# Gated cross-attention with an expert layer: TensorE's batch loop written out, attended output evicted in halves, and some work reordered

### Which function is being tuned?

```python
h = layernorm(x)                           # (8, 512, 512)
q = (layernorm(h) * g_norm) @ Wq         # 512 -> 1024
k, v = split(context @ Wkv)              # 384 -> 2 * 1024, plus one null row
attn = softmax(mask(q @ k.T))            # 16 heads, 512 x 78
y = layernorm((attn @ v) @ Wout) * g_out # 1024 -> 512
x1 = x + tanh(g_xattn) * y
out = x1 + tanh(g_ffn) * (layernorm(x1) @ W[idx] + b[idx])
```

### What was edited?

TensorE's program no longer has a loop: batches 2 to 6 are written out too. The other engines keep theirs. The attended output in the four banks is evicted in two halves, of two banks each, by ScalarE (high part) and VectorE (low part), and TensorE waits for one half before the scores and for the other at the start of the next slot. In expert slots two of the three matmuls of the projection's second tile come ahead of the wait for the expert's result and of the value products. On VectorE the transpose of the probabilities comes before the low part of x and before the row maximum. In the tail one low part of z moves to a later place, and GpSimd adds the biases after the powers.

```diff
-        def values_out():
+        def values_out(h):
-            return ps[:, SCORE:SCORE + 4, TAIL:N]
+            return ps[:, SCORE + 2 * h:SCORE + 2 * h + 2, TAIL:N].rearrange("p q (t n) -> p q t n", n=SQ)
...
-        def run(engine, slot, drain):
+        def run(engine, slot, drain, rolled=True):
-            for b in range(2):
+            for b in range(2 if rolled else B - 1):
                 for u in range(NU):
                     slot(b, u)
-            with engine.Fori(2, B - 1) as b:
-                for u in range(NU):
-                    slot(b, u)
+            if rolled:
+                with engine.Fori(2, B - 1) as b:
+                    for u in range(NU):
+                        slot(b, u)
...
# TensorE, slot
+                if yv:
+                    when(pe, s_o_lo, 2 * (g - 2))
...
+                ahead = 2 if ff else 0
...
                     rows_free(b, u, 1)
+                    project(u, 1, range(ahead))
...
-                        project(u, 1, (0,))
+                        project(u, 1, (ahead,))
                     weigh_values(vu)
                 if yv:
-                    project(u, 1, (1, 2))
+                    project(u, 1, range(ahead + 1, 3))
...
                 if pv:
-                    when(pe, s_o_lo, g - 1)
+                    when(pe, s_o_lo, 2 * (g - 2) + 1)
...
-            run(pe, slot, drain)
+            run(pe, slot, drain, rolled=False)
...
# ScalarE, attended_hi
+                for h in range(2):
+                    act.activation(by_quarter(output_of(u, 2)[0], h), values_out(h), ACT.Copy).then_inc(s_o_hi, 1)
...
# VectorE, attended_lo and slot
+                for h in range(2):
+                    when(dve, s_o_hi, 2 * (b * NU + u - 2) + h + 1)
+                    dve.tensor_tensor(by_quarter(lo, h), values_out(h), by_quarter(hi.bitcast(F32), h),
+                                      ALU.subtract).then_inc(s_o_lo, 1)
...
+                if zt is not None:
+                    z_lo(*zt, CROSS)
+                if pv:
+                    turn_prob(g - 2, u)
                 if xt is not None:
                     x_lo(b + 1, xt, CROSS)
-                if zt is not None:
-                    z_lo(*zt, CROSS)
                 if sv:
                     top(b, u)
-                if pv:
-                    turn_prob(g - 2, u)
...
# VectorE, tail
                 if t == 0:
+                    z_lo(B - 1, TT - 1, CROSS)
                     result(B - 1, 1, WORK, xin)
...
# GpSimd, drain and tail
+                    pool.wait_ge(s_prob, B * NU)
                     add_bias(B - 1, TT - 1)
...
-                if t:
-                    add_bias(B, t - 2)
-                    add_bias(B, t - 1)
                 z_power(B, t)
                 z_power(B, t + 1)
-            add_bias(B, 2)
-            add_bias(B, 3)
+            for t in range(TT):
+                add_bias(B, t)
```

More of the change, by code:

```diff
@@ L289, in output_of, with by_quarter @@
             return o_hi[:, i, :], o_lo[:, i, :]
-        def values_out():
-            return ps[:, SCORE:SCORE + 4, TAIL:N]
-        def by_quarter(ap):
-            return ap.rearrange("p (t q n) -> p q t n", q=P // SQ, n=SQ)
+        def values_out(h):
+            return ps[:, SCORE + 2 * h:SCORE + 2 * h + 2, TAIL:N].rearrange("p q (t n) -> p q t n", n=SQ)
+        def by_quarter(ap, h):
+            return ap.rearrange("p (t q n) -> p q t n", q=P // SQ, n=SQ)[:, 2 * h:2 * h + 2]
         def spread(ap):
@@ L716, in drain @@
                 g = B * NU + u
+                if u == 0:
+                    pe.wait_ge(s_o_lo, 2 * (g - 2))
                 if u == 1:
@@ L731, in drain @@
                     project(u, 3)
-                    pe.wait_ge(s_o_lo, g - 1)
+                    pe.wait_ge(s_o_lo, 2 * (g - 1))
                 else:
@@ L854, in attended_hi @@
                 when(act, s_pv_mm, g - 1)
-                act.activation(by_quarter(output_of(u, 2)[0]), values_out().rearrange("p q (t n) -> p q t n", n=SQ),
-                               ACT.Copy).then_inc(s_o_hi, 1)
+                for h in range(2):
+                    act.activation(by_quarter(output_of(u, 2)[0], h), values_out(h), ACT.Copy).then_inc(s_o_hi, 1)
             def slot(b, u):
@@ L1103, in attended_lo @@
             def attended_lo(b, u):
-                when(dve, s_o_hi, b * NU + u - 1)
                 hi, lo = output_of(u, 2)
-                dve.tensor_tensor(by_quarter(lo), values_out().rearrange("p q (t n) -> p q t n", n=SQ),
-                                  by_quarter(hi.bitcast(F32)), ALU.subtract).then_inc(s_o_lo, 1)
+                for h in range(2):
+                    when(dve, s_o_hi, 2 * (b * NU + u - 2) + h + 1)
+                    dve.tensor_tensor(by_quarter(lo, h), values_out(h), by_quarter(hi.bitcast(F32), h),
+                                      ALU.subtract).then_inc(s_o_lo, 1)
             def slot(b, u):
@@ L1121, in slot @@
                     unmask(b, u, 1)
+                if zt is not None:
+                    z_lo(*zt, CROSS)
+                if pv:
+                    turn_prob(g - 2, u)
                 if xt is not None:
                     x_lo(b + 1, xt, CROSS)
-                if zt is not None:
-                    z_lo(*zt, CROSS)
                 if sv:
                     top(b, u)
-                if pv:
-                    turn_prob(g - 2, u)
+                if not prev:
+                    late_stats, x_new = x_new, []
                 for t in x_new[:1]:
@@ L1147, in slot @@
                     attended_lo(b, u)
+                for t in late_stats if not prev else []:
+                    x_stats(b + 1, t)
                 if prev and u == 2:
@@ L1182, in drain @@
                     attended_lo(B, u)
-                if u == 2:
-                    z_lo(B - 1, TT - 1, CROSS)
             run(dve, slot, drain)
```

### Where does the old version spend its time?

How to read it: one execution, slowest core, us unless ns; L and a number is a source line. 1 busy time by engine, 2 the same in 40 slices (tenths; PEclk the granted TensorE clock), 3 DMA queues, 4 the chain that set the end, 5 groups by cost and what they waited for, 6 DMA issues and landing times.

```text
span 721.3 us, 18674 instructions
## 1 busy us (share of the span) xinstructions
PE 675.5 (94%) x7546; PEld 513.9 (71%) x7546; DVE 503.1 (70%) x991; ACT 247.2 (34%) x391; POOL 274.6 (38%) x311
## 2 busy tenths in 40 slices
PE   7998899999999979999799998999899999999986
PEld 6986677677777767777677776777677777777665
DVE  5845777687668856687567874687576875578773
ACT  6523342533235222342224331343224422323311
POOL 3102324335434434235342543334343454236432
PEclk9999999999999998999999998999999999999998
DMA  7992424211141210411114201402104001300211
GB/s 235 305 272 73 128 75 126 66 40 37 54 122 34 61 40 16 139 39 37 41 50 107 72 2 54 123 32 60 41 15 110 19 28 54 109 2 2 75 44 59
DMA packets 34775, 53.99 MB, mean 75 GB/s; under 512 B 12417, under 2 KB 12433, under 8 KB 34697
## 3 DMA queue, kind: packets, MB, share of 16 engines
q1 hardware_dynamic: 34309, 52.44, 24.1%
q0 software_dynamic: 384, 0.36, 0.2%
q10 hardware_dynamic: 4, 0.00, 0.0%
HBM read 39.35 MB, written 13.43 MB: 73 GB/s over the span
## 4 chain that ended last, share of the span: by engine, by line
PE 84%; DVE 7%; issue 4%; ACT 2%; DMA 1%; POOL 0%; DVEq 0%; SPq 0%; ACTq 0%
PE ps L635 24%; PE ps L522 14%; PE ps L524 14%; PE ps L523 13%; PE ps L613 8%; PE ps L586 6%; PE ps L592 3%; PE ps L528 3%; DVE row L1074 2%; ACT q_sb L873 1%; DMA stage<-in_L_xattn_Wkv 1%; DVE row L1045 1%; DVE s_sum L1091 1%; ACT prob L844 0%; DVE row L1038 0%
## 5 line engine op out<-in xcount | busy, mean ns | idle before, releaser
L1261 POOL TENSOR_TENSOR prob<-prob,s_top 128x624 f32<-128x624 f32 x64 | 79.0, 1234 | 233.9 <-DVE s_top L1086 233.9
L635 PE MATMUL ps<-wo_hi,o_hi 128*128 128x512 f32 x256 | 105.3, 411 | 15.3 <-DVE row L1074 6.8
L522 PE MATMUL ps<-xt_hi,wq_hi 128*128 (+1 forms) x256 | 108.3, 423 | 0.0
L635 PE MATMUL ps<-wo_hi,o_lo 128*128 128x512 f32 x256 | 107.6, 420 | 0.0
L635 PE MATMUL ps<-wo_lo,o_hi 128*128 128x512 f32 x256 | 101.4, 396 | 1.3 <-DVE o_lo L1106 0.7
L523 PE MATMUL ps<-xt_hi,wq_lo 128*128 (+1 forms) x256 | 102.5, 400 | 0.0
L524 PE MATMUL ps<-xt_lo,wq_hi 128*128 (+1 forms) x256 | 102.5, 400 | 0.0
L1307 POOL TENSOR_TENSOR prob<-prob,s_rcp 128x624 f32<-128x624 f32 x63 | 81.3, 1291 | 52.9 <-DVE s_rcp L1094 52.9
L873 ACT ACTIVATE q_sb<-ps 128x512 f32<-128x512 f32 x64 | 38.3, 599 | 165.3 <-PE ps L524 165.3
L1080 DVE TENSOR_TENSOR prob<-ps,mask_bias 128x312 f32<-128x312 f32 x128 | 55.8, 478 | 44.7 <-PE ps L586 44.1
L855 ACT ACTIVATE o_hi<-ps 128x512 fp32r<-128x512 f32 x64 | 38.3, 598 | 130.7 <-PE ps L613 130.7
(11 more groups left out here) (117 smaller groups left out, 1148.4 us busy)
## 6 DMA issues: line engine op xcount, KB each, us to landing
xin<-in_x SPq DMA_DIRECT2D x32, 256.0 KB, 2.8
v_sb<-v_dram SPq DMA_DIRECT2D x64, 128.0 KB
x_res<-in_x SPq DMA_DIRECT2D x8, 1024.0 KB, 5.7
out<-row SPq DMA_DIRECT2D x28, 256.0 KB, 2.0
stage<-in_L_xattn_Wkv SPq DMA_DIRECT2D x6, 512.0 KB, 6.0
k_dram<-k_st SPq DMA_DIRECT2D x8, 308.0 KB, 5.1
k_sb<-k_dram SPq DMA_DIRECT2D x16, 154.0 KB, 3.0
stage<-in_L_xattn_Wq SPq DMA_DIRECT2D x4, 512.0 KB, 5.8
```

The lines of the kernel that those rows point to most:

```text
L522: pe.matmul(out_ap, a_hi, b_hi, start=(first and n == 0), stop=False)
L635: mm = pe.matmul(ps[:, t, :], *pairs[n], start=(yu == 0 and n == 0), stop=(yu == NU - 1 and n == 2))
L1261: pool.tensor_tensor(prob[:, i, :, 0:JN], prob[:, i, :, 0:JN], spread(s_top[:]), ALU.subtract)\
```

### What were the times without the change?

| | |
|---|---|
| time, median of 3 runs (lowest, highest) | 716.15 us (716.13, 721.4) |
| the profiled execution, its span | 723.39 us, 721.3 us |
| mean granted clock of TensorE | 0.976 of full speed (2.4 GHz) |
| TensorE busy (matmul) | 675.5 us, 94% |
| VectorE busy | 503.1 us, 70% |
| GpSimd, ScalarE busy | 274.6 us, 247.2 us |
| the chain that ended last, by engine | TensorE 84%, VectorE 7%, issue 4% |
| eight projection matmuls in a row, on that chain | 2.06 us |

### What happened to the run time?

The edit saved 3.4% of the run time.

The changed kernel took 695.03 us (median; 692.99 to 695.77), the kernel before 718.77 us beside it: a ratio of 0.9664, with a 95% interval of 0.9608 to 0.972. Its profiled execution took 695.77 us, with a span of 693.7 us and a mean granted clock of 0.998, against 721.3 us and 0.976 before. Twelve executions of the kernel before, timed beside the experiments, took 715.11 to 722.38 us with mean clocks of 0.990 down to 0.976, so the traced execution of it is one of the longer ones.

The account below looks back on a forecast made before the run. TensorE was taken to bound the kernel (84% of the span's last-ending chain). 716 us less 18, 3 and 1 was given as 695 us, plus 2 us made 697 us, range 690 to 705 us.

Parts of the forecast that it names:

- the loop: TensorE's loop return between batches: writing the loop out removes idle gaps and low clock, about 18 us, all on the chain.
- the expert slots: Wait for the expert's result: two matmuls ahead cover 0.5 us, gaining some 3 us over seven slots 0, nothing elsewhere.
- the tail: End of the kernel, with its changed order: perhaps 1 us gained.
- 2 us of reserve: Added to the summed time because the profiled execution was longer than the timed ones and its gaps may be too.
- 13.7 us of pauses: TensorE idle four times before a batch's first transpose with nothing to wait for, 13.7 us in all; writing out removes it.
- 5 us of low clock: Matmul time lost to low clock after the four gaps: about half of four times 2.7 us, some 5 us.
- The other engines' returns: VectorE keeps its loop; its own return was taken to cost less than 0.87 us of idle that TensorE ended.
- The strongest counter-case: Hidden loop returns of VectorE, ScalarE and GpSimd each show 3 us, 28 results come 0.3 us later: near 713 us.

### Why was the prediction right?

The main cause of the gain is that TensorE's program no longer returns to the head of a loop. With the loop written out alone the kernel took 701.35 us against 719.14 us, 17.8 us less; with the loop put back into the changed kernel it took 712.51 us against 695.03 us, 17.5 us more. The whole change gained 718.77 - 695.03 = 23.7 us. The forecast was 697 us, from a sum of 18 us for the loop, 3 us for the expert slots (those in which TensorE also multiplies with the expert's matrix) and 1 us for the tail, plus 2 us of reserve. The sum has a slip: 716 less 18, 3 and 1 is 694 us, not 695 us. The gain without the reserve, 22 us, lies 1.7 us below the measured one.

- **The loop, forecast 18 us, measured 17.5 to 17.8 us.** The forecast had 13.7 us of pauses and 5 us of low clock behind them. The mechanism was right, and the traces show both parts. In the traced execution of the kernel before, the four slots behind a return (a slot is the work of one unit of two heads) took 17.32, 16.11, 17.06 and 16.07 us, and 11.16 to 11.22 us with the loop written out: 66.56 - 44.74 = 21.8 us. Of these 13.7 us were pauses, so about 8 us came from the clock, which was at 0.50 for 5.34 us after the first pause. What the forecast left out is that the pauses had also let VectorE catch up. Without them the next slot took about 11.58 us instead of 11.18 us, which gives back about 4 x 0.4 = 1.6 us. That execution, 723.39 us, was one of the longer ones; by the medians the clock's part is 17.8 - 13.7 + 1.6 = 5.7 us, if the pauses were as long in the others. So the 5 us were near, and it was partly luck that the term came out whole: more than 5 us of low clock and the 1.6 us given back made up for each other.
- **The cost goes by the return.** With two of the four returns left the kernel took 711.04 us, 8.1 us less than before, and had two unexplained pauses of 3.1 us; only the slots behind those two were long (15.86 and 16.90 us).
- **The other engines' returns stay hidden, as forecast.** The strongest counter-case was that VectorE, ScalarE and GpSimd, which keep their loops, would show returns of 3 us of their own. With TensorE's loop gone the slots at the return are 11.16 to 11.22 us, no longer than other expert slots.
- **The expert slots: the mechanism was right, and where the gain falls was missed.** The forecast was that the transpose, placed before the row maximum, makes the expert's result about 0.5 us later, that two matmuls ahead of the wait cover 0.5 us, and that only slots 0 gain, 3 us in seven of them. Counted from the eviction of the slot's queries, the result in slot 6 of batch 1 began 171.22 - 168.45 = 2.77 us after it in the kernel before and 170.89 - 167.74 = 3.15 us after it in the changed one: 0.38 us of delay. The low part of z, which comes first in that slot, began 2.2 us ahead of the eviction in both kernels, and the row maximum behind it 1.59 us ahead before and 0.68 us after; so the transpose makes the delay, and not the halved eviction. Slot 0 went from about 11.58 us (loop written out alone) to 11.14 us, 0.44 us of the forecast 0.5 us. But against the kernel before only batch 2 gained that (11.59 to 11.16 us); the forecast took it for typical, and behind the four returns slot 0 had 11.18 us already, because of the pauses. So in these four the gain only pays back the 1.6 us that the written-out loop had lost there. The other expert slots gained too, 11.18 to 11.07 us, where nothing was forecast. Without the matmuls ahead the expert slots took about 11.5 us and the kernel 706.67 us, 11.6 us more than the full change: they pay for a delay that the same change makes.
- **The tail, forecast 1 us, was mis-sized.** With the old order of the tail the kernel took 697.36 us, 2.3 us more than with the new one. GpSimd's bias additions no longer run beside two VectorE operations on the chain (1.79 and 1.70 us before, 0.81 and 0.73 us after). In the profiled execution of the old order the clock of one 5 us stretch of the tail was also only 0.66, so part of the 2.3 us may be the clock.

The errors are thus in sizes: 1.6 us given back behind the returns, which was not forecast, less than 3 us in slots 0 but something in the other expert slots, and the tail 2.3 us rather than 1 us. Everything besides the loop came to 701.35 - 695.03 = 6.3 us, where 4 us were forecast. What the halved eviction is worth was not tried by itself, and not all of the 6.3 us is traced to an edit.

The Trainium skill's page "TensorE: Matmul & The Clock Gate" (Part 1, The HAM clock gate) says that the array's clock has two levels, 1.2 and 2.4 GHz, chosen by how busy the engine has been. The trace agrees: 1.00 before the pause of 3.56 us, and 0.50 for 5.34 us after it.

### What carries over to other kernels?

On an engine that is busy without a break, look at the return of its hardware loop: an idle stretch with no releaser, once per iteration and before the first instruction of the body, was here time that writing the loop out gave back, together with the low clock behind it: 17.8 / 4, about 4.5 us a return. An engine with slack may keep its loop, as VectorE, ScalarE and GpSimd did here. When an order makes a shared result later, check that the engine that waits has other work to put ahead of the wait: here the kernel took 11.6 us more with that work put back behind the wait, all else the same.

### What did the runs show of the hardware?

- A return of TensorE's loop left it idle for 3.1 to 3.6 us, with the long body of a whole batch, while VectorE's return stayed within 0.56 us of idle time that TensorE ended. The Trainium skill's "Advanced Engine Details and Errata" (Sequencer and Instruction Queues, Control Flow Timing) gives a branch about 51 to 108 ns; the pause measured here is about thirty times the larger figure, so the branch by itself doesn't explain it. The traces point to the loading of instructions: in each of the four pauses one load of 0.02 MB on the instruction queue begins within 1 us of TensorE falling idle and another 0.5 to 1.6 us after it starts again, while elsewhere between 185 and 360 us such loads are 6 to 16 us apart. The whole kernel has 67 of them with four returns, 63 with two and 60 written out. That TensorE waits for these loads was not tried and is not shown.
- The low clock after a pause of nearly equal length lasted unequally long: in the 6 us behind the four pauses the mean granted clock was 0.55, 0.75, 0.55 and 0.74, and the slots there were 17.32, 16.11, 17.06 and 16.07 us, although the pauses were between 3.3 and 3.6 us.
- VectorE's gain operation, which in the kernel before took 0.84 us in slot 6 of batch 1, took 1.38 us after the change. It now begins 0.40 us into GpSimd's product with the reciprocals of 1.23 us (171.46 us and 171.06 us), before 0.94 us into it (171.83 us and 170.89 us). It costs nothing there, because VectorE then waits 0.75 us for ScalarE. The Trainium skill's "GPSIMD Engine Reference" (Specifications) says that GpSimd shares its SBUF interfaces with VectorE, with contention when VectorE has two SBUF inputs; these rows agree, and so do the two operations of the tail.
